# Masked-attention stage: inverse root of the norms by logarithm and exponential on ScalarE, shared gate by exponential and reciprocal

**Profiler page.** The page is one execution under the profiler, slowest core; times in us unless marked ns, Lnnn a source line. Parts: engine busy times, 40 slices in busy tenths (PEclk is TensorE's granted clock), DMA queues, the critical chain, the costliest instruction groups (busy, mean ns, idle before and its releaser), DMA issues. The chain is left out here.

```text
span 809.1 us, 16988 instructions
## 1 busy us (share of the span) xinstructions
PE 607.8 (75%) x3754; PEld 508.6 (63%) x3755; DVE 447.0 (55%) x1785; ACT 308.3 (38%) x948; POOL 362.3 (45%) x411
## 2 busy tenths in 40 slices
PE   2799999976689999927687777468898989898300
PEld 1588888865467666715576566367787878787200
DVE  3576776643244444436776764225565656565398
ACT  2677777731234333414433432033333333333000
POOL 4134334330033333322777877315464655555640
PEclk9999999986799999965979987579999999999755
DMA  5644345210543321125767753177665555344297
GB/s 152 175 119 131 113 112 174 111 38 15 154 149 105 97 58 55 44 78 156 252 214 240 240 208 124 73 223 254 226 181 158 181 162 157 90 135 130 86 353 314
DMA packets 79385, 122.08 MB, mean 151 GB/s; under 512 B 16157, under 2 KB 65116, under 8 KB 79202
## 3 DMA queue, kind: packets, MB, share of 16 engines
q1 hardware_dynamic: 62146, 81.75, 34.3%
q0 software_dynamic: 14592, 37.28, 12.5%
q10 hardware_dynamic: 2592, 2.41, 0.9%
HBM read 74.12 MB, written 53.55 MB: 158 GB/s over the span
## 5 line engine op out<-in xcount | busy, mean ns | idle before, releaser
L1218 POOL DMA_INDIRECT results<-moe_y,moe_place_and_weight x176 | 172.6, 981 | 231.3 <-DVE moe_place_and_weight L1176 92.3
L1084 PE MATMUL bank<-w_in,moe_rowsT 128*128 x704 | 175.8, 372 | 0.0
L512 POOL DMA_INDIRECT lists<-route_rows,route_slots x128 | 126.4, 987 | 92.3 <-DVE route_slots L494 59.5
L1098 PE MATMUL banks<-w_out,moe_hiddenT 96*128 (+1 forms) x448 | 130.6, 391 | 31.0 <-DVE moe_hiddenT L1181 30.8
L1084 PEld LDWEIGHTS bank<-w_in,moe_rowsT 128*128 128x128 f32 x704 | 129.9, 195 | 20.7 <-issue 2.0
L1098 PEld LDWEIGHTS banks<-w_out,moe_hiddenT 96*128 96x128 f32 (+1 forms) x448 | 71.5, 191 | 43.2 <-issue 40.2
L1181 DVE COPY moe_hiddenT<-bank 96x128 f32<-96x128 f32 (+1 forms) x176 | 55.5, 315 | 62.0 <-issue 34.0
L1077 PE MATMUL bank<-ident,moe_rows 128*128 128x128 f32 x352 | 70.6, 284 | 24.0 <-DMA moe_rows<-lists 17.9
L1124 ACT ACTIVATE moe_rowsT<-bank 128x256 f32<-128x256 f32 x176 | 66.7, 379 | 42.7 <-PE bank L1077 41.7
L1134 ACT ACTIVATE moe_silu<-bank 128x96 f32<-128x96 f32 x128 | 32.0, 250 | 132.3 <-PE bank L1084 129.1
L1077 PEld LDWEIGHTS bank<-ident,moe_rows 128*128 128x128 f32 x352 | 49.5, 146 | 46.3 <-DMA moe_rows<-lists 19.7
(11 more groups left out here) (176 smaller groups left out, 1072.3 us busy)
## 6 DMA issues: line engine op xcount, KB each, us to landing
moe_rows<-lists SPq DMA_DIRECT2D x128, 160.0 KB, 2.3
finish_results<-results SPq DMA_DIRECT2D x16, 768.0 KB, 6.3
moe_rows<-lists SPq DMA_DIRECT2D x48, 144.5 KB, 2.2
w_in<-in_wgu SPq DMA_DIRECT2D x16, 384.0 KB, 4.1
w_in<-in_w SPq DMA_DIRECT2D x16, 352.0 KB
lists<-zrow SPq DMA_DIRECT2D x32, 160.0 KB
masked_results<-results SPq DMA_DIRECT2D x16, 256.0 KB, 4.7
w_out<-in_wd SPq DMA_DIRECT2D x16, 192.0 KB, 4.9
```

Source lines behind the costliest of these rows:

```text
L512: pool.indirect_dma_start(m.lists[r.l.n][:, :], bass.IndirectOffsetOnAxis(ap=r.slot[:, t % 2, k:k + 1], axis=0), r.pay[:, t % ROWS, :], No ...
L1084: last = mm(gu_ps[k % 2][:, 0:2 * f], xT[:, k % 2, c, :], m.w_in[:, c, bass.ds(e * (2 * f), 2 * f)], start=(c == 0), stop=(c == DC - 1))
L1098: last = mm(y_ps[k % 2][:, 0:D], hT[:, k % 2, c, :], w_out[:, c, bass.ds(e * D, D)], start=(c == 0), stop=(c == kc - 1))
L1218: pool.indirect_dma_start(m.res[l.n][:, :], bass.IndirectOffsetOnAxis(ap=at[:, k, 0:1].bitcast(U32), axis=0), y[:, k, :], None, bounds_che ...
```

**Timings so far.**

| what | us |
|---|---|
| busy over the span: TensorE matmul | 607.8 (75%) |
| busy: VectorE | 447.0 (55%) |
| busy: ScalarE | 308.3 (38%) |
| busy: GpSimd | 362.3 (45%) |
| masked stage: GpSimd's first inverse root starts at | 362.28 |
| masked stage: GpSimd's first send starts at | 381.94 |
| masked stage: GpSimd's last send starts at | 515.19 |
| 440 to 470 us: GpSimd busy of 30.00 | 23.60 |
| 440 to 470 us: VectorE busy of 30.00 | 21.62 |
| ScalarE's loads of function tables in the whole kernel | 4 of 1.283 |

**Computes.**

```python
def _layernorm(x, axis=-1, eps=1e-05):
    m = jnp.mean(x, axis=axis, keepdims=True)
    v = jnp.var(x, axis=axis, keepdims=True)
    return (x - m) / jnp.sqrt(v + eps)
...
    x = x + _L1_xattn_ref(_layernorm(x, axis=-1), ctx_2048, mask_BxS2_bk0)   # masked softmax attention
    x = x + _L1_ffn_ref(_layernorm(x, axis=-1), ...)
...
def _L1_ffn_ref(hidden_states, gate_w, wg, wu, wd, sg, su, sd):
    scores = jax.nn.sigmoid(x @ gate_w)
    topk_w, topk_i = jax.lax.top_k(scores, TOP_K)          # 6 of 32 experts
    topk_w = topk_w / (jnp.sum(topk_w, axis=-1, keepdims=True) + 1e-20)
    ...
    shared = jax.nn.silu(hidden_states @ sg) * (hidden_states @ su) @ sd
    return routed + shared
```

**Modification.** In the masked stage the inverse root moves from GpSimd to ScalarE, as exp(-0.5 ln(variance + eps)); VectorE's addition of eps goes, since the logarithm takes eps as its bias. GpSimd keeps the six sends of a tile, one after another. The shared gate becomes exp(-gate) and an addition of 1 on ScalarE, a reciprocal and a product with the gate on VectorE; the second layer's weights are no longer halved. ScalarE's function tables are loaded ahead of three stages, for the masked one a set that holds both the exponential and the logarithm.

```diff
@@ attend_heads, ScalarE @@
+                act.preload_act_table_set("exp_and_others")
                 act.wait_ge(s_init, 4)
@@ attend_heads, VectorE @@
-                    v.tensor_scalar(m.sw_out[1][:, :, :], m.sw_out[1][:, :, :], 0.5, None, ALU.mult).then_inc(s_halved, 1)
+                    last.then_inc(s_halved, 1)
@@ experts, ScalarE @@
+                act.preload_act_table_set("silu_and_others")
                 pipeline(act, step, n, RING, 0, 4)
@@ attend_masked, ScalarE @@
+                def norm_rstd(i):
+                    if not n.sides(i):
+                        return
+                    for side in n.sides(i):
+                        act.wait_ge(n.s_mv[side], n.tile(i, side) + 1)
+                    nc.scalar.activation(n.var[:, i % 2, :], n.mv[:, i % 2, :, 1], ACT.Ln, bias=eps[:, :]).then_inc(n.s_var, 1)
+                    act.wait_ge(n.s_var, i + 2)
+                    nc.scalar.activation(n.rstd[:, i % 2, :], n.var[:, i % 2, :], ACT.Exp, scale=-0.5).then_inc(n.s_rstd, 1)
...
-                    nc.scalar.activation(tanh[:, t % 2, :, :], gates, ACT.Tanh, scale=0.5).then_inc(s_tanh, 1)
+                    nc.scalar.activation(tanh[:, t % 2, :, :], gates, ACT.Exp, scale=-1.0).then_inc(s_neg, 1)
+                    act.wait_ge(s_neg, t + 1)
+                    nc.scalar.activation(tanh[:, t % 2, :, :], tanh[:, t % 2, :, :], ACT.Copy, bias=1.0).then_inc(s_tanh, 1)
...
                         router_act_hT(nc, act, r, s_gu, i - 2)
+                    norm_rstd(i)
                     if shared:
                         shared_gates(i - 3)
...
+                act.preload_act_table_set("natural_log_exp_and_others")
+                act.wait_ge(s_eps, 1)
@@ attend_masked, GpSimd @@
-                def step(i):
-                    half = l.top // 2
-                    if exists(i - 3, NT):
-                        router_pool_send(nc, pool, m, r, n, i - 3, range(half))
-                    norm_rstd(nc, pool, m, n, i)
-                    if exists(i - 3, NT):
-                        router_pool_send(nc, pool, m, r, n, i - 3, range(half, l.top))
-
-                each_slot(step, 1, 3)
+                for t in range(NT):
+                    router_pool_send(nc, pool, m, r, n, t, range(l.top))
@@ attend_masked, VectorE @@
+                def sigmoid_gates(t):
+                    dve.wait_ge(s_tanh, t + 1)
+                    v.reciprocal(tanh[:, t % 2, :, :], tanh[:, t % 2, :, :]).then_inc(s_sig, 1)
+
                 def silu(t):
-                    dve.wait_ge(s_tanh, t + 1)
-                    v.scalar_tensor_tensor(tanh[:, t % 2, :, :], tanh[:, t % 2, :, :], 1.0, gates, ALU.add, ALU.mult).then_inc(s_silu, 1)
+                    dve.wait_ge(s_sig, t + 1)
+                    v.tensor_tensor(tanh[:, t % 2, :, :], tanh[:, t % 2, :, :], gates, ALU.mult).then_inc(s_silu, 1)
...
-                    norm_var(nc, dve, n, i)
...
                         sum_sigmoids(t2)
                     if shared:
+                        sigmoid_gates(t3)
+                    if routed:
+                        recip_sum(t2)
+                    if shared:
                         silu(t3)
                     if routed:
-                        recip_sum(t2)
                         weights(t2)
...
+                v.memset(eps[:, :], EPS).then_inc(s_eps, 1)
```

More of the change, by code:

```diff
@@ L932, in halve @@
                         v.tensor_scalar(m.sbias[0:fs, c, 2:3], m.sbias[0:fs, c, 0:1], 0.5, None, ALU.mult)
-                        v.tensor_scalar(m.sw_out[0][0:fs, c, :], m.sw_out[0][0:fs, c, :], 0.5, None, ALU.mult)
-                    v.tensor_scalar(m.sw_out[1][:, :, :], m.sw_out[1][:, :, :], 0.5, None, ALU.mult).then_inc(s_halved, 1)
+                        last = v.tensor_scalar(m.sw_out[0][0:fs, c, :], m.sw_out[0][0:fs, c, :], 0.5, None, ALU.mult)
+                    last.then_inc(s_halved, 1)
                 def step(i):
@@ L1254, in attend_masked @@
         s_valid, s_rec, s_pT, s_pT_sb, s_o, s_x = sem("valid_made"), sem("scale_done"), sem("probsT_ps"), sem("probsT_sb"), sem("out_ps"), sem("x_done")
+        eps = sb("eps", [P, 1])
+        s_eps, s_neg, s_sig = sem("eps_made"), sem("negated_gate_exps"), sem("gate_sigmoids")
         s_exps, s_rs, s_recip = sem("negated_exps"), sem("rsum"), sem("recip_done")
```

**After the run.** Slower: a run takes 2.5% more time than it did.

The changed kernel took 833.81 us (median of four runs, 829.06 to 837.58) against 814.14 us for the kernel before in the same comparison: a ratio of 1.0246 with a 95% interval of 1.0183 to 1.0308. It is slower by 2.5%, where 807 us (798 to 818) had been forecast. The profiled execution took 834.72 us, with a span of 833.0 us.

A forecast was written before the change was run, and what follows sets the result against it. With GpSimd's floor at 7.6 us a tile, VectorE (about 8.0) and ScalarE would bound the masked stage at about 8.1. Gains of some 5 us, 2 us and 1 us make 8: 815 to 807 us, range 798 to 818.

The forecast's parts named there:

- the period of 8.1 us: Masked stage: VectorE about 8.0 us a tile, ScalarE close; period falls from 8.4 to about 8.1, some 5 us over 16 tiles.
- the small chance that it gave to the fallen clock: Whole kernel: 0.13 for slower by over 1%; a TensorE clock drop was one named way to 825 us.
- the power: GpSimd, masked stage: inverse root of 0.72 us a tile; taking it away lowers GpSimd's floor to 7.6 us.
- the shift: VectorE, masked stage: waits 2.05 us a tile for GpSimd's power; should no longer wait after the change.
- the tables might be reloaded between logarithm and exponential: ScalarE: alternative way to the slower side, kernel at 825 us; slower by over 1% had chance 0.13.
- The reciprocal's length: VectorE, shared gate: reciprocal of 96x256 estimated at 1.65 us, from 6 ns an element.
- a later hidden tile: ScalarE's round: about 0.4 us added because the shared product waits for the later hidden tile.
- the way to 825 us: TensorE's clock drops, ScalarE and VectorE's round passes 9 us, nothing absorbs it; slower by over 1% had chance 0.13.
- The theory that the reciprocal's length explains everything: Follow-up theory, masked stage: with a short reciprocal the clock holds, 1.5 us of each tile's ring go, 793 to 805 us.
- The longer hand-overs and the addition of 1 on ScalarE: Follow-up rival, masked stage: these are at fault, so the short reciprocal still takes 820 us or more; no chance given.
- The earlier start and the table loads: 2 us from the masked stage's start and end, 1 us from ScalarE's table loads moved ahead of the work.

The follow-up runs named there:

- the cheap gate: Changed kernel with one exponential on ScalarE and one multiply on VectorE as gate, no addition of 1, no reciprocal: 801.68 us, ratio 0.9884.

**Why the forecast was wrong.**

The forecast was 807 us, a gain of about 8; the change cost 2.5% (833.81 against 814.14 us). The main cause is the new shared gate. Its reciprocal of 96x256, 1.74 us on VectorE, lies in a ring, a chain of hand-overs from VectorE to TensorE to ScalarE and back to VectorE for the next tile, and this ring came to pace the masked stage. In it TensorE's granted clock was low in two tiles of three, which cost about as much again as the reciprocal. With the new gate alone, and the root left on GpSimd, the kernel took 1.028 of the kernel before; with the norms' move alone it took 0.9884. Two steps of the forecast failed: the period of 8.1 us that it added up for VectorE and ScalarE, and the small chance that it gave to the fallen clock.

- **That GpSimd paced the stage, and that freeing it of the power would lower its floor to 7.6 us a tile: right.** With the norms' move alone the first eleven intervals between tiles were 7.6 to 7.8 us, where the kernel before needed 8.46 in the mean. The logarithm and the exponential did fit into ScalarE's idle time, and the shift no longer waited.

- **That the tables might be reloaded between logarithm and exponential: it did not happen.** ScalarE loads one table ahead of the masked stage (1283 ns) and none in it. The Trainium skill, page "ScalarE: Activation LUTs", section "Table sets: the hidden batching unit", says that one set holds both functions; the trace agrees.

- **The reciprocal's length: right.** It was put at 1.65 us from the reciprocals of 1 and 38 elements (these two give 1.68), and took 1.74. From 1 element (156 ns) to 256 it costs 6.2 ns an element; the product of the same shape took 417 ns in all, a quarter of the reciprocal. The Trainium skill, page "VectorE: DVE Perf Modes", section "First, the fixed hardware budget", says that the reciprocal is an iterative division with a repeat count of 8; no run here shows the count.

- **That VectorE and ScalarE would then need about 8.1 us a tile: this step failed, by about 0.5 us even at the full clock.** It added up VectorE's work as if VectorE were nearly full, and gave the wait for TensorE only 0.4 us more, for a later hidden tile. But in the changed kernel VectorE idles 3.1 to 3.5 us in slow tiles, ahead of the router's own small reciprocal, which comes once a tile. What the added reciprocal holds up is the place of the chosen experts, made after it, and TensorE's router product waits for that place (6.3 us in six tiles of the trace), because in the kernel both use one bank. With the clock held at 1.00 by four needless matmuls a tile in TensorE's idle time, the ring measures 8.55 us: VectorE 3.3, TensorE 3.3, ScalarE 1.8, the rest hand-overs (the needless matmuls end 0.14 us after the place is ready, so at most that is their own). That is already more than the 8.46 us of the kernel before, and the kernel with the clock held up took 1.0038 of the kernel before. So even at the full clock nothing was left of the gain. No run made the reciprocal after the place, so what that order would save is not known.

- **That TensorE's clock would matter only in an unlikely case: this step failed too, and cost more.** The forecast did name it, as the way to 825 us: where the clock drops, the round of ScalarE and VectorE grows past 9 us and nothing absorbs it. But it gave only a chance of 0.13 to a kernel slower by over 1%. That way came true, and more strongly. The granted clock in the middle of the stage (387 to 480 us) was 0.87 before and 0.72 after, and a tile took 10.25 us in the mean: 8.8 in every third through most of the stage, 10.1 to 11.2 in the others. TensorE's part of the ring is 5.5 us in such a tile, against 3.3 at a clock of 1.00. With the clock held up by needless matmuls the same kernel went from 1.0246 to 1.0038 of the kernel before: about 17 of the 20 us lost.

- **Which of the two, reciprocal or clock?** Both, and they add. Four kernels show it, as ratios to the kernel before: the change as it is 1.0246; with the reciprocal on 8 of 256 columns 1.0069; with the clock held up 1.0038; with both, and two needless matmuls a tile in place of four, 0.9812. Either remedy is worth about 2%, and taking both lands on GpSimd's 7.6 us a tile. The theory that the reciprocal's length explains everything fell with the second of these, which had been expected to reach 793 to 805 us and took 814.5: at a clock of 0.66 its tiles still took 10.5 to 10.7 us. Nor does the reciprocal alone bring the clock down: with the norms' move alone, and no reciprocal in the gate, it fell to 0.67 from the tenth tile on.

- **The longer hand-overs and the addition of 1 on ScalarE: no cost where GpSimd paces the stage at the full clock, otherwise not told apart.** They are in the kernel with the short reciprocal and the clock held up, which ran at GpSimd's 7.6 us a tile. They do lengthen the ring: from one router reciprocal to the next VectorE took 7.44 us in that kernel, against 6.99 with the norms' move alone at the same clock, and the short reciprocal itself is 0.19 of the difference. Without the needless matmuls the clock fell below 0.7 in the fifth tile with the short reciprocal and in the tenth with the norms' move alone. Whether these operations brought the fall forward is not shown, and no run left them out and kept the whole reciprocal.

- **Why the kernel before suffered little from its own low clock.** From one router reciprocal on VectorE to the next, its tiles at a clock of 0.80 took 8.4 us like those at 1.00. Its three tiles below 0.7 took 10.1, 10.2 and 9.2 us, but the next one made up for part of each (7.6, 7.3 and 7.9), since the ring had room to go faster than GpSimd's 8.4. In the sends only two long intervals were left of it, 9.47 and 9.15 us. Holding its clock up too changed nothing that can be measured (0.9974, interval 0.9928 to 1.002). The change took this room away, and the clock was low in two tiles of three instead of three of 15. The Trainium skill, page "TensorE: Matmul & The Clock Gate", section "HAM oscillation — how this bites in real kernels", describes a matmul kernel whose clock falls again in every round because TensorE waits for a DMA there; the changed kernel shows that with waits on other engines, its clock going from 1.00 to 0.50 within most tiles.

- **The earlier start and the table loads (3 us forecast): not told apart.** The first send came 1.25 us earlier counted from the stage's first instruction on VectorE; what the other preloads brought is lost in the differences between runs. After the last send the kernel took 2.2 us longer than before, not shorter.

**What to carry to other kernels.**

When work is taken off the engine that paces a stage, follow the ring of hand-overs that paces it next from one tile to the same point in the next, every wait in it included, and price TensorE's part at both clock levels that the trace shows. An operation on an engine with idle time still costs if it lies in that ring: at the full clock the ring took 8.55 us with the whole reciprocal and 7.44 with one shorter by 1.55 us. If the slower pacer leaves the ring room to catch up after a tile at a low clock, removing it brings the bill, so look in the kernel before at the tiles with a low clock and at the ones behind them. Change one half at a time: here the norms' move alone gained 1.2%, the gate alone lost 2.8%, and both together lost 2.5%.

**What the runs showed that was not expected.**

Needless work made the kernel faster: four matmuls of 128x256 a tile, about 2.1 us of TensorE's time, took the granted clock from 0.72 to 1.00 in the stage and the ratio from 1.0246 to 1.0038. And at a low clock the length of the gate matters little. From one router reciprocal on VectorE to the next, tiles in the middle of the stage at 0.67 to 0.69 took 10.3 us with the cheap gate, 10.6 to 10.7 with the short reciprocal and 10.7 to 11.2 with the whole one. At a clock of 1.00 the same three took 7.0, 7.4 and 8.55 us (the last with the clock held up).

What sets off a fall is not shown. With the norms' move alone TensorE was busy 5.65 us in the tile before the clock fell, as in the tiles ahead of it, at a clock of 1.00.
